# Where the last edge-counting windows, head 0's neighbour maximum and the first half units of attention are placed

**Profiler page.** One profiled execution on the slowest core, in us unless ns is written; L12 is line 12 of the kernel. 1 busy time (PEld: TensorE's weight loads), 2 busy tenths in 40 slices (PEclk: granted clock), 3 DMA queues, 4 the chain that ended last, 5 costly groups with the idle time before them and its releaser, 6 DMA issues.

```text
span 2475.8 us, 36703 instructions
## 1 busy us (share of the span) xinstructions
PE 1983.8 (80%) x13300; PEld 1520.2 (61%) x13300; DVE 1369.0 (55%) x2732; ACT 776.2 (31%) x1601; POOL 788.4 (32%) x719
## 2 busy tenths in 40 slices
PE   4968988899778988988976497577789999793991
PEld 3735655566557677677665476533678888683770
DVE  5487566766597577577277664712683124651111
ACT  2442222201565465364254443210330001220110
POOL 4550002100575366365343243410123401401002
PEclk9989999999889999999988799588799999885995
DMA  6210000021600000000100131278311200024554
GB/s 190 81 45 20 14 14 20 11 81 51 242 14 7 26 14 14 26 14 14 32 1 1 61 79 57 66 305 323 66 33 58 64 1 1 1 82 128 204 191 137
DMA packets 84320, 172.68 MB, mean 70 GB/s; under 512 B 20049, under 2 KB 50161, under 8 KB 80075
## 3 DMA queue, kind: packets, MB, share of 16 engines
q1 hardware_dynamic: 69211, 131.88, 15.8%
q0 software_dynamic: 12800, 32.85, 4.4%
q10 hardware_dynamic: 2160, 5.90, 0.6%
HBM read 134.61 MB, written 37.38 MB: 69 GB/s over the span
## 4 chain that ended last, share of the span: by engine, by line
PE 55%; DVE 23%; DMA 6%; issue 5%; ACT 5%; POOL 2%; SPq 2%; DVEq 1%; POOLq 0%; ACTq 0%
PE bank L636 13%; PE bank L638 13%; PE bank L637 13%; PE bank L632 9%; PE bank L721 3%; DVE WK L1624 3%; DVE WK L1811 3%; DVE WK L1817 2%; DVE R1t L1835 2%; DVE WK L1839 2%; DMA WK<-in_L_ffn_wo_dram 2%; DMA R1t<-scr_xm 2%; ACT WK L1217 2%; PE bank L665 2%; ACT WK L1209 2%
## 5 line engine op out<-in xcount | busy, mean ns | idle before, releaser
L1479 POOL TENSOR_TENSOR WK<-WK 125x250 f32<-125x250 f32 x225 | 167.6, 745 | 272.4 <-DVE WK L1817 258.5
L636 PE MATMUL bank<-WK 125*128 125x250 f16 x800 | 229.9, 287 | 9.1 <-issue 9.1
L637 PE MATMUL bank<-WK 125*128 125x250 f16 x800 | 228.1, 285 | 0.0
L638 PE MATMUL bank<-WK 125*128 125x250 f16 x800 | 227.3, 284 | 0.0
L1482 POOL TENSOR_TENSOR WK<-WK 125x1250 f16<-125x1250 f32 x50 | 143.1, 2863 | 67.4 <-ACT WK L1192 67.4
L1705 DVE TENSOR_SCALAR CTt<-CTt 125x125 f16 x416 | 124.7, 300 | 67.4 <-issue 36.7
L1706 DVE TENSOR_SCALAR R1t<-CTt,MISC 125x500 f16 x416 | 151.3, 364 | 0.0
L1811 DVE SCALAR_TENSOR_TENSOR WK<-WK,MISC 125x1250 f32<-125x1250 f32 x50 | 111.4, 2227 | 52.8 <-ACT WK L1209 52.8
L636 PE MATMUL bank<-CTt,RTt 128*125 128x384 f16 x360 | 120.4, 334 | 23.4 <-DVE RTt L1622 23.4
L721 PE MATMUL bank<-R1t,CTt 125*125 x416 | 106.3, 394 | 32.5 <-DVE R1t L1706 24.9
L1217 ACT ACTIVATE WK<-WK,MISC 125x250 f32<-125x250 f32 x250 | 103.9, 491 | 81.3 <-DVE WK L1811 81.3
(11 more groups left out here) (369 smaller groups left out, 5629.0 us busy)
## 6 DMA issues: line engine op xcount, KB each, us to landing
CTt<-in_L_ffn_W_dram POOLq DMA_DIRECT2D x16, 1152.0 KB, 10.0
WK<-in_L_ffn_wi_dram SPq DMA_DIRECT2D x12, 1152.0 KB, 10.9
WK<-in_L_ffn_wo_dram SPq DMA_DIRECT2D x12, 1152.0 KB, 13.8
R1t<-in_L_gnn_W_dram SPq DMA_DIRECT2D x64, 128.0 KB, 2.3
WK<-in_L_mix_W_qkv_dram SPq DMA_DIRECT2D x18, 384.0 KB, 3.7
scr_in<-CTt SPq DMA_DIRECT2D x1, 6912.0 KB, 29.2
WK<-in_L_mix_w_qkv_dram SPq DMA_DIRECT2D x18, 384.0 KB, 3.1
CTt<-in_L_gnn_W_dram SPq DMA_DIRECT2D x4, 1536.0 KB, 10.5
```

What stands on the lines that cost most here:

```text
L636: nc.tensor.matmul(o, lhsT[0], rhs[0], start=first, stop=False)
L637: nc.tensor.matmul(o, lhsT[0], rhs[1], start=False, stop=False)
L638: return nc.tensor.matmul(o, lhsT[1], rhs[0], start=False, stop=last)
L1479: do(g.tensor_tensor(S, U[0:TP, 0, :] if t == 1 else S, U[0:TP, t, :], ALU.add), sem("P_sums") if t == t0 + HT - 1 else None)
```

**Old kernel.**

- median of 3 runs: 2477.42 us (2477.33 to 2477.48)
- profiled execution, own time: 2477.52 us
- span in the profile: 2475.8 us
- PE busy: 1983.8 us (80%)
- DVE busy: 1369.0 us (55%)
- ACT busy: 776.2 us (31%)
- POOL busy: 788.4 us (32%)
- chain that ended last: PE 55%, DVE 23%, DMA 6%, issue 5%, ACT 5%, POOL 2%

**Computes.**

```python
# x: 1250 x 768 f32, 40000 edges src -> dst (sorted by dst)
xn = _layernorm(x)
x = x + GAT(xn, edges, W1, a1_src, a1_dst, b1, W2, a2_src, a2_dst, b2) + linear_attention_mix(xn) # 12 heads, then W_proj
x = x + switch_moe_16_experts(_layernorm(x))
xn = _layernorm(x)
x = x + GCN(xn, edges) + l2norm_mix(xn)
x = x + moe_8_experts(_layernorm(x))

# one GAT layer (layer 1: 4 heads of 512, concatenated; layer 2: 1 head of 768), self loops added to the edges
def _gat_layer(x, src, dst, W, a_src, a_dst, b, heads, d_out, concat):
    N = x.shape[0]
    h = (x @ W).reshape(N, heads, d_out)
    as_n = jnp.einsum('nhd,hd->nh', h, a_src)
    ad_n = jnp.einsum('nhd,hd->nh', h, a_dst)
    e = jax.nn.leaky_relu(as_n[src] + ad_n[dst], NEG_SLOPE)
    e_max = jax.lax.stop_gradient(jax.ops.segment_max(e, dst, num_segments=N))
    ex = jnp.exp(e - e_max[dst])
    denom = jax.ops.segment_sum(ex, dst, num_segments=N)
    alpha = ex / (denom[dst] + 1e-16)
    msg = alpha[:, :, None] * h[src]
    out = jax.ops.segment_sum(msg, dst, num_segments=N)
    out = out.reshape(N, heads * d_out) if concat else out.mean(axis=1)
    return out + b
```

**Patch.** Windows 18 to 24 are placed beside rows 0 to 6 of the projection. VectorE then adds the self loops and takes head 0's neighbour minimum with the remaining rows 7, 8 and 9 of the projection between (after neighbours 2, 5 and 8); head 0's masks get a place of their own. TensorE turns the minimum after row 1 of h1 and makes the coefficient rows after row 2, where it was after rows 5 and 6 (t == T // 2 and T // 2 + 1). The first half units of both attentions are interleaved: lines and exponents of half unit 1 come before the exponential of half unit 1 and the counting of half unit 0, and the splits of h1 rows 3 to 9 stand between and behind them.

```diff
--- before.py
+++ after.py
@@ -34,7 +34,7 @@
 HT = T // 2
 TC = IC // TP
 LEAD = 3
-PROJ_WINDOWS = (1, 2, 4, 5, 7, 8, 9)
+PROJ_WINDOWS = tuple(range(NW - 18))
 MH, MD, MM = 12, 64, 256
 
 KV_SCALE = MD ** -0.5 * MD ** -0.5 / MM
@@ -81,7 +81,7 @@
     for h in range(H1):
         for t in range(T):
             g += [("h1", h, t)]
-            if h == 0 and t == T // 2:
+            if h == 0 and t == 1:
                 g += [("max1", 0, i) for i in range(3)]
         for c in range(NC):
             g += [("den1", h, c), ("agg1", h, c, 0), ("rden1", h, c)] + [("agg1", h, c, f) for f in range(1, FC)]
@@ -245,6 +245,9 @@
                 return []
             return [("rows" if h else "agg", n) for n in range(T)]
 
+        def mask_place(n):
+            return (masks0 if n < T else masks1 if n < H1 * T else masks2)[n % 2]
+
         def agg_done(eng, u):
 
             filled(eng, *(("agg1", u // NC, u % NC, FC - 1) if u < H1 * NC else ("agg2", (u - H1 * NC) * TC + TC - 1, 1)))
@@ -327,6 +330,7 @@
         W1s = [CTt[:, 3072 * i:3072 * (i + 1)].rearrange("p (k n) -> p k n", k=KD) for i in range(2)]
         wprod = [wk(6500 + 1536 * i, 1536, "p (k n) -> p k n", k=KD // 2) for i in range(2)]
         minacc = R1t[:, 3072:3072 + N]
+        masks0 = [R1t[:, 4322 + N * i:4322 + N * (i + 1)] for i in range(2)]
         masks1 = [R1t[:, 4322:4322 + N], CTt[:, 9322:9322 + N]]
 
         Hh = parts(wk(0, 5120), "p (t n) -> p t n", t=T)
@@ -839,11 +843,11 @@
                 split(("W1h", h))
                 for t in range(T):
                     h1_rows(h, t)
-                    if h == 0 and t == T // 2:
+                    if h == 0 and t == 1:
                         pe.wait_ge(sem("min_rows"), 1)
                         for i in range(3):
                             max_tiles(i, minacc, "max1", 0, i)
-                    if h == 0 and t == T // 2 + 1:
+                    if h == 0 and t == 2:
                         pe.wait_ge(sem("coef_cols"), 1)
                         coef_rows(0, 0, 0)
                         coef_rows(1, 0, 1)
@@ -1169,19 +1173,17 @@
 
                 if n >= 2:
                     act.wait_ge(sem("masks_used"), n - 1)
-                do(A((masks1 if n < H1 * T else masks2)[n % 2][0:TP, :], CT[0:TP, n % T, :], ACT.Relu, bias=big[0:TP, :], scale=-BIG), sem("masks"))
+                do(A(mask_place(n)[0:TP, :], CT[0:TP, n % T, :], ACT.Relu, bias=big[0:TP, :], scale=-BIG), sem("masks"))
 
             def h1_high(h, t):
                 high(("h1", h, t), Hh[0][0:TP, t, :], lambda b: b[0:TP, :])
 
             act.wait_ge(sem("loops_in"), 1)
             act.wait_ge(sem("big_set"), 1)
-            for t in range(T // 2):
-                mask(2 * t)
-                mask(2 * t + 1)
+            for t in range(T):
+                mask(t)
+            for t in range(3):
                 h1_high(0, t)
-            h1_high(0, T // 2)
-            h1_high(0, T // 2 + 1)
 
             def high_part(q):
 
@@ -1228,12 +1230,20 @@
 
             act.wait_ge(sem("coef_cols"), 1)
             act.wait_ge(sem("xm_kept"), 16 * T)
-            for q in range(LEAD):
-                if q:
-                    high_part(q - 1)
-                lines(q)
-                exponential(q)
-                h1_high(0, T - LEAD + q)
+            lines(0)
+            lines(1)
+            exponential(0)
+            h1_high(0, 3)
+            h1_high(0, 4)
+            exponential(1)
+            high_part(0)
+            h1_high(0, 5)
+            h1_high(0, 6)
+            lines(2)
+            high_part(1)
+            exponential(2)
+            for t in range(7, T):
+                h1_high(0, t)
             n_q = 2 * H1 * NC
             for h in range(H1):
                 for t in range(T) if h else ():
@@ -1265,9 +1275,13 @@
             for t in range(TC * (NC - 2), T):
                 h2_high(t)
             act.wait_ge(sem("coef_cols"), H1 + 1)
-            for q in range(n_q, n_q + 2 * NC + 1):
-                if q > n_q:
-                    high_part(q - 1)
+            lines(n_q)
+            lines(n_q + 1)
+            exponential(n_q)
+            exponential(n_q + 1)
+            high_part(n_q)
+            for q in range(n_q + 2, n_q + 2 * NC + 1):
+                high_part(q - 1)
                 if q < n_q + 2 * NC:
                     lines(q)
                     exponential(q)
@@ -1740,29 +1754,14 @@
                     low(("kv", p, s), kvw[1][:, s, :, :], kv_bank, kvw[0][:, s, :, :], KV_SCALE, ALU.mult)
                 for c, (c0, cn) in enumerate(COLS):
                     low(("at", p, c), ATp[p][1][:, c0:c0 + cn], lambda b: b[:, 0:cn], ATp[p][0][:, c0:c0 + cn])
-            for t in range(T):
-                if t + 1 in PROJ_WINDOWS:
-                    window(18 + PROJ_WINDOWS.index(t + 1))
-                v.wait_ge(sem(f"in_x{t}"), 32)
-                for i in range(2):
-                    filled(v, "proj", t, i)
-                    o = xt[t][0:TP, i * HALF:(i + 1) * HALF]
-                    do(V.tensor_tensor(o, o, bank("proj", t, i)[0:TP, 0:HALF], ALU.add), freed("proj", t, i))
-
             def h1_low(h, t):
                 low(("h1", h, t), Hh[1][0:TP, t, :], lambda b: b[0:TP, :], Hh[0][0:TP, t, :])
 
-            v.wait_ge(sem("window_emptied"), NW)
-            for t in range(T):
-                do(V.tensor_tensor(CT[0:TP, t, t * TP:(t + 1) * TP], CT[0:TP, t, t * TP:(t + 1) * TP], ident[0:TP, 0:TP], ALU.add))
-            do.settle()
-            do(V.tensor_copy(small[0:TP, 0:1], AS[0:TP, 0, 0:1]), sem("loops_in"))
-
             def neighbours(n, acc, col):
 
                 t = n % T
                 v.wait_ge(sem("masks"), n + 1)
-                m = (masks1 if n < H1 * T else masks2)[n % 2]
+                m = mask_place(n)
                 a = acc[0:TP, :]
                 if t == 0:
                     do(V.tensor_scalar(a, m[0:TP, :], AS[0:TP, t, col:col + 1], None, ALU.subtract), sem("masks_used"))
@@ -1770,6 +1769,30 @@
                     do(V.scalar_tensor_tensor(a, m[0:TP, :], AS[0:TP, t, col:col + 1], a, ALU.subtract, ALU.min), sem("masks_used"))
                 do.settle()
 
+            def proj_rows(t):
+
+                v.wait_ge(sem(f"in_x{t}"), 32)
+                for i in range(2):
+                    filled(v, "proj", t, i)
+                    o = xt[t][0:TP, i * HALF:(i + 1) * HALF]
+                    do(V.tensor_tensor(o, o, bank("proj", t, i)[0:TP, 0:HALF], ALU.add), freed("proj", t, i))
+
+            for w in range(18, NW):
+                window(w)
+                if w > 18:
+                    proj_rows(w - 19)
+            proj_rows(NW - 19)
+            v.wait_ge(sem("window_emptied"), NW)
+            for t in range(T):
+                do(V.tensor_tensor(CT[0:TP, t, t * TP:(t + 1) * TP], CT[0:TP, t, t * TP:(t + 1) * TP], ident[0:TP, 0:TP], ALU.add))
+            do.settle()
+            do(V.tensor_copy(small[0:TP, 0:1], AS[0:TP, 0, 0:1]), sem("loops_in"))
+            for t in range(T):
+                neighbours(t, minacc, 0)
+                if t in (2, 5, 8):
+                    proj_rows(NW - 18 + t // 3)
+            do(V.tensor_copy(small[0:TP, 0:1], AS[0:TP, 0, 0:1]), sem("min_rows"))
+
             def next_neighbours(h, slot):
 
                 if slot in next_head(h):
@@ -1791,17 +1814,12 @@
                 do.settle()
                 return do(V.tensor_tensor(Bc[0:TP, h, :], AS2[0:TP, :, dcol], Mx[0:TP, h, :], ALU.subtract))
 
-            for t in range(T // 2):
-                neighbours(2 * t, minacc, 0)
-                neighbours(2 * t + 1, minacc, 0)
-                if t == T // 2 - 1:
-                    do(V.tensor_copy(small[0:TP, 0:1], AS[0:TP, 0, 0:1]), sem("min_rows"))
-                h1_low(0, t)
-            h1_low(0, T // 2)
+            h1_low(0, 0)
+            h1_low(0, 1)
             coef_columns(0, ("max1", 0), 4)
             do.settle()
             do(V.tensor_copy(small[0:TP, 0:1], AS[0:TP, 0, 0:1]), sem("coef_cols"))
-            h1_low(0, T // 2 + 1)
+            h1_low(0, 2)
 
             def exponents(q):
 
@@ -1858,10 +1876,18 @@
                         neighbours(H1 * T + t, minacc2, 0)
 
             v.wait_ge(sem("in_b1"), 16)
-            for q in range(LEAD):
-                exponents(q)
-                counted(q)
-                h1_low(0, T - LEAD + q)
+            exponents(0)
+            exponents(1)
+            counted(0)
+            h1_low(0, 3)
+            h1_low(0, 4)
+            counted(1)
+            h1_low(0, 5)
+            h1_low(0, 6)
+            exponents(2)
+            counted(2)
+            for t in range(7, T):
+                h1_low(0, t)
             for h in range(H1):
                 for t in range(T) if h else ():
                     h1_low(h, t)
@@ -1901,9 +1927,12 @@
             do.settle()
             do(V.tensor_copy(small[0:TP, 0:1], AS[0:TP, 0, 0:1]), sem("coef_cols"))
             q0 = 2 * H1 * NC
```

(9 more changed lines are left out.)

**Effect.** Change in run time: -0.57%.

In the same rounds the changed kernel took 2463.63 us (median of 4, 2460.20 to 2468.09) and the kernel before 2477.45 us: a ratio of 0.9943 with a 95% interval of 0.9929 to 0.9957, 13.8 us less by the medians. The profiled execution is the slowest of the four: it took 2468.09 us, its span is 2466.4 us, so only 9.4 us shorter than the span of the profile before.

The account below looks back on a forecast made before the run. TensorE was taken as the bound, stopping at the head of each attention. Sum: 2477.4 us, minus 14 kept in the first attention, plus 1 for a pause in the second, gives 2464 us; range 2456 to 2474.

Parts of the forecast that it names:

- TensorE's 17.9 us wait for the last split of h1 would go: First attention, head 0: row 9's split comes earlier, its half units run under remaining projection rows, and the 17.9 us go.
- Head 0's rows: End of head 0's projection in the first attention: forecast near 648 to 652 us, with their split close behind.
- only a part would stay: First attention, unit 1: GpSimd still stands for head 1's weight piece behind the fills; about 14 of 18 to 20 us kept.
- the fills' 5 to 7 us: Zero fills ahead of head 1's weights: issued some 5 to 7 us earlier, second weights being split after the maximum.
- cheaper sums on GpSimd: GpSimd's sums in the first attention: less contended, included in the about 14 us kept, no size of their own.
- a quicker projection: First projection: a small gain in its own pace, included in the about 14 us kept, no size given.
- the second attention would give nothing: Second attention: its chain runs through the 42.05 us reload; next exponent starts at 1439.63 us whatever the order before.
- The 1 us set aside for a longer pause of TensorE there: Second attention, ahead of unit 1: a longer TensorE pause may cost 1 us at a low clock.
- the way to the other side: First projection: seven windows cost TensorE about 1 us each, last row stored 5 us later, time 2479 us; slower given 0.06.

**Why the prediction was right.**

**The main cause.** Two things held the first attention, and the change moved both, because the counting windows, head 0's neighbour maximum and the coefficients come earlier: TensorE's 17.9 us stop for the split of h1 row 9 went, and the weight piece of head 1 that GpSimd needs ahead of unit 1 landed 6.9 us earlier. The piece moved less than the stop, so it became the limit: GpSimd stood 21.3 us for it, since DMA brought it only behind zero fills, TensorE stood 16.2 us ahead of unit 1 where it had stood 6.2, and 8.7 us of the lead were lost again. At the reciprocal of unit 0 the changed kernel was 19.7 us ahead, at that of unit 1 10.9 us, at the end of layer 1 13.1 us, and the median time fell by 13.8 us (0.9943, interval 0.9929 to 0.9957; 11.1 us in a second set on another chip). With the new placement but the first attention's half units one after another, the ratio was 0.9954; with the interleaving alone, in the old placement, 0.9984. There TensorE's stop was gone too (1.6 us left), but the piece was taken up at 675.36 us as before. With the fills moved out of the way in both kernels the change was worth 20.5 us (2476.69 to 2456.23 us, on one chip).

**That TensorE's 17.9 us wait for the last split of h1 would go** was right. VectorE took the windows at nearly one in each row: its waits for TensorE there fell from 24.0 to 7.1 us. Head 0's rows ended near 650 us, where 648 to 652 us was forecast; the last one was split at 650.37 us instead of 668.82.

**That only a part would stay**, because GpSimd would still stand for the piece behind the fills, was right. The forecast kept 14 of 18 to 20 us; the trace kept 13.1 of 19.7 at the end of layer 1. The total fits better than its terms, and that is in part luck: at unit 1, where the forecast had its reason, only 10.9 us were kept. Beside the fills' 5 to 7 us the forecast left 7 to 9 us to cheaper sums on GpSimd and a quicker projection. The sums gave 4.0 us, and the projection gave nothing there, its last store leaving the queue 2.0 us later. The other 2.2 us came back in later units, on a way that the forecast did not have and that I did not follow. The chain of waits of the changed kernel runs through the place (start, us, what):

```profile
633.06 19.67 SPq L548
652.78 15.46 DMA R1t<-in_L_gnn_W_dram
668.36 0.40 POOL R1t L1459
...
674.54 2.51 POOL WK L1496
677.13 2.09 ACT WK L1211 x5
679.24 1.26 DVE WK L1829
```

SyncE's queue is held by a fill for 19.7 us, the piece lands 15.5 us later, GpSimd splits three pieces, sums unit 1's first half and makes its low part, and only then may ScalarE and VectorE begin the next half unit. Moving the fills behind the last head's weights removed this: unit 1's reciprocal came at 687.2 instead of 694.4 us and the kernel took 24.3 us less than the one before, where the change alone took 11 to 14. The same move in the kernel before brought 3.8 us and no earlier unit 1, so there the fills cost little, and they became the limit only when the wait in front of them had gone.

**Why unit 1 is 10.9 us ahead.** The sum closes: 6.9 us because the piece landed earlier (668.36 for 675.27 us), and 4.0 us because GpSimd's work after it met no VectorE work. In the kernel before the first sums and their low part took:

```profile
678.56 5.69 POOL L1479 TENSOR_TENSOR WK<-WK 125x250 f32<-125x250 f32 x4
684.21 3.77 POOL L1482 TENSOR_TENSOR WK<-WK 125x1250 f16<-125x1250 f32 x1
```

In the changed kernel VectorE was itself waiting, and they took 2.8 and 1.2 us less:

```profile
671.63 2.91 POOL L1493 TENSOR_TENSOR WK<-WK 125x250 f32<-125x250 f32 x4
674.50 2.55 POOL L1496 TENSOR_TENSOR WK<-WK 125x1250 f16<-125x1250 f32 x1
```

**That the fills would be issued 5 to 7 us earlier** was slightly short: 7.6 us (629.04 for 636.59). The reason given, that GpSimd splits head 0's second weights after the neighbour maximum and no longer against it, holds. One subtraction ran beside it in the kernel before and clear of it in the changed one:

```profile
619.79 1.76 POOL L1447 TENSOR_TENSOR CTt<-R1t,CTt 128x256 f16<-128x256 f32 x1
```

```profile
617.90 0.67 POOL L1461 TENSOR_TENSOR CTt<-R1t,CTt 128x256 f16<-128x256 f32 x1
```

The Trainium skill, "SBUF — State Buffer", section "Who interferes with whom", has VectorE and GpSimd share one pair of SBUF ports under an exclusive lock. By that rule GpSimd's work is dear only beside VectorE work that takes these ports, and the trace agrees: the same instruction took 1.76 us beside the neighbour maximum, which reads SBUF twice, and 0.67 us beside VectorE's reduction of a bank.

**That the second attention would give nothing** was right. Its chain runs through the reload of the stored rows, 42.8 us long, whichever order the half units have; with its half units one after another again the kernel took 2467.85 us and with them interleaved 2467.66 on the same chip. The 1 us set aside for a longer pause of TensorE there isn't confirmed; between the last unit of layer 1 and that of layer 2 passed 161.07 and 160.41 us with the interleaving, 161.25 without, and 160.33 in the kernel before.

**That seven windows in a row could slow the projection** was the way to the other side, with 1 us lost at each window and the last store 5 us later. It came only in small part: TensorE's waits for VectorE's one-hot vectors were 1.3 us in all (0.4 at most) after 1.4 before. The stores left the queue 2.0 us later, at 609.12 us and not 607.15, but GpSimd's quicker splits made more than that good before the fills, and head 0's rows ended 2 us earlier than before.

What stays open is a lead that changes behind the attentions, where the change does nothing. The first experts took 119.5 us in the one profile of the kernel before and 123.6 and 125.2 us in two of the changed one, but also 120.1 and 123.5 us in the two kernels with the fills late, one of either placement. So the lengths scatter, but whether the change has a share in them is not shown.

**What to carry to other kernels.**

When a long wait at the head of a stage is removed, look at the next thing that every engine waits for there, and price the gain at the second unit and not at the first: here 19.7 us became 10.9 in one unit. A bulk transfer that nobody needs soon, put ahead of small loads in one queue, costs little while something else is later (3.8 us in the kernel before), and becomes the limit when that goes (moving it brought 8.7 us at the end of layer 1 in the changed one). Read an ordering change against the DMA that ends the wait: the second attention's order was worth nothing in front of a 42 us reload.

**What the runs showed of the hardware.**

The pause of TensorE moved with the wait, and so did the granted clock. TensorE's stretch before unit 0 in the kernel before, then the one before unit 1 in the changed kernel (us, busy and instructions of PE, PEld, DVE, ACT, POOL, then the granted clock, DMA share and GB/s):

```profile
652.00:670.00 18.00, 0.25 (x1) 0.28 (x2) 9.90 (x6) 9.98 (x20) 6.66 (x7) 0.56 1.02 372
```

```profile
670.00:686.00 16.00, 1.13 (x5) 1.05 (x6) 6.66 (x5) 7.29 (x14) 15.23 (x15) 0.56 0.08 25
```

In both the clock is at 0.56 of full speed on average, close to the lower of its two levels (1.2 of 2.4 GHz), while TensorE does nearly nothing; in the stretches before them it had been busy at 1.00. And the scatter of one kernel is as large as some effects here: the kernel before ranged from 2477.33 to 2479.09 us in 4 executions on the first chip, from 2475.77 to 2484.78 us in 20 on the second and from 2474.61 to 2484.28 us in 14 on the third, so that effects of 4 us had to be read from single stretches of the traces and not from the times.
